# Low-rank output matmuls with 128 weight columns, both halves of the activations at once

## The diff under test

A low-rank matmul loads 128 weight columns, the 32 of this tile and, unused, those that follow; the tile of weights is padded by 96 columns for the last one. It takes the high and the low activations of an image as 256 moving columns, so there are two matmuls per tile f in place of four. The sums of the high and the low activations then stand side by side in PSUM, for both images in partitions 0 to 31. ScalarE copies the first sum to a new SBUF tile, VectorE adds the second, and project and low_part read the tile in place of PSUM. VectorE does its additions after 10 of the 16 products of the warp that stood ahead of low_part. TensorE's down(0) waits for the additions of the iteration before.

```diff
-        cuts_now = np.cumsum([0, 2 * N_IA, F, 2 * N_OA, 2 * D]).tolist()
+        cuts_now = np.cumsum([0, 2 * N_IA, F, 2 * N_OA + 96, 2 * D]).tolist()
...
+        low_sum = sb("low_sum", [128, 2 * T])
...
+        low_by = low_ps[:, :].rearrange("p (k s t) -> p k s t", k=2, s=2)
...
+                def sum_low():
+
+                    for k in range(2):
+                        dve.wait_ge(low_copy, i * 2 + 2)
+                        now = low_sum[k * 64:k * 64 + 32, k * T:(k + 1) * T]
+                        v.tensor_tensor(now, now, low_by[0:32, k, 1], ALU.add).then_inc(low_sum_ready, 1)
...
                 if ahead:
-                    products(0, 0, 0, 16, w + 1)
+                    products(0, 0, 0, 10, w + 1)
                 if ffn:
-                    low_part(low_o, low_ps, low_o_hi, low_o_ready)
+                    sum_low()
+                if ahead:
+                    products(0, 0, 10, 16, w + 1)
+                if ffn:
+                    low_part(low_o, low_sum, low_o_hi, low_o_ready)
...
-                def project(out, ps, filled, ready):
-
-                    act.wait_ge(filled, i + 1)
+                def project(out, ps, filled, ready, per=1):
+
                     for k in range(2):
+                        act.wait_ge(filled, i * per + (1 + k * (per - 1)))
...
                 if ffn:
-                    project(low_o, low_ps, low_o_ps, low_o_hi)
+                    act.wait_ge(low_o_ps, i + 1)
+                    for k in range(2):
+                        s.activation(low_sum[k * 64:k * 64 + 32, k * T:(k + 1) * T], low_by[0:32, k, 0], ACT.Copy).then_inc(low_copy, 1)
+                    project(low_o, low_sum, low_sum_ready, low_o_hi, 2)
...
                     if f == 0:
                         ge(pe, x2_ready, i * 2)
+                        ge(pe, low_sum_ready, i * 2)
...
                     for k in range(2):
-                        for hs in range(2):
-                            low = t.matmul(low_ps[k * 64:k * 64 + 2 * R, images(k)], ewoaT[:, k, f, :], hidden_parts[:, hs, f % RING, k * T:(k + 1) * T],
-                                           start=(first and hs == 0), stop=(end and hs == 1))
+                        at = (k * FT + f) * 2 * R
+                        low = t.matmul(low_by[:, k], oa_now[:, at:at + 128], hidden_parts[:, :, f % RING, k * T:(k + 1) * T],
+                                       start=(first and k == 0), stop=(end and k == 1))
```

More of the change, by code:

```diff
@@ L99, in build @@
         ewibT = ib_now
-        ewoaT = oa_now.rearrange("p (k t c) -> p k t c", k=2, t=FT)
+        ewoaT = oa_now[:, 0:2 * N_OA].rearrange("p (k t c) -> p k t c", k=2, t=FT)
         ewobT = ob_now.rearrange("p (s d) -> p s d", s=2)
@@ L235, in build @@
         low_o_hi = sem("low_o_hi")
+        low_copy = sem("low_copy")
+        low_sum_ready = sem("low_sum_ready")
         low_o_ready = sem("low_o_ready")
```

## What the kernel has to compute

```python
hidden_i = jax.nn.relu(hidden_i)                       # 2048 wide
hidden_o = jnp.einsum('bsf,df->bsd', hidden_i, wo)
hidden_o += ALPHA * jnp.einsum('bsr,dr->bsd', jnp.einsum('bsf,rf->bsr', hidden_i, common_wo_a), common_wo_b)
hidden_o += _expert_lora(hidden_i, expert_ids, experts_wo_a, experts_wo_b)   # rank 16, one expert per image
...
x = x + _L0_cond_ref(x, fside_Bx2_0, condB_angle)      # warp: bilinear gather
x = x + _L1_cond_ref(x, itok_B_0_7, ...)               # the block above
x = x + _L2_cond_ref(x, ..., itok_B_0_2)               # masked softmax pooling
x = x + _L3_cond_ref(x, itok_B_0_8, ...)               # adapter and layer norm
```

## The kernel as it stood

| | |
|---|---|
| time, median of 3 | 2321.6 us (2320.87 to 2323.15) |
| profiled execution | 2322.0 us, span 2320.3 us |
| TensorE matmuls (PE) | 2184.1 us busy, 94% |
| TensorE weight loads (PEld) | 1399.8 us, 60% |
| VectorE (DVE) | 1965.9 us, 85% |
| ScalarE (ACT) | 881.5 us, 38% |
| GpSimd (POOL) | 964.5 us, 42% |
| low-rank output matmuls, L1359 | 2048 of 128x32 weights, 128 columns, 225 ns each |

### One profiled run, no edit

How to read it: one execution, slowest core, us unless ns; L and a number is a source line. 1 busy time by engine, 2 the same in 40 slices (tenths; PEclk the granted TensorE clock), 3 DMA queues, 4 the chain that set the end, 5 groups by cost and what they waited for, 6 DMA issues and landing times.

```text
span 2320.3 us, 54177 instructions
## 1 busy us (share of the span) xinstructions
PE 2184.1 (94%) x15422; PEld 1399.8 (60%) x15422; DVE 1965.9 (85%) x6594; ACT 881.5 (38%) x2292; POOL 964.5 (42%) x1062
## 2 busy tenths in 40 slices
PE   7898999999999999999999999999999999999996
PEld 4565566665666566566666666566656656566663
DVE  7367799998989898998989899898989899899943
ACT  1213344433434343334434334344434434344431
POOL 3314344544435444444444345444443454444201
PEclk6557999999999999999999999999999999999997
DMA  8763545565656555665566555655665556554322
GB/s 192 169 166 83 123 131 132 128 148 128 136 129 153 132 127 127 136 140 126 129 151 144 127 121 133 137 135 119 151 143 130 132 120 145 128 138 113 97 71 64
DMA packets 338986, 303.58 MB, mean 131 GB/s; under 512 B 191390, under 2 KB 260200, under 8 KB 337622
## 3 DMA queue, kind: packets, MB, share of 16 engines
q1 hardware_dynamic: 294518, 184.32, 34.1%
q0 software_dynamic: 42496, 109.09, 20.4%
q10 hardware_dynamic: 1632, 6.29, 0.8%
HBM read 273.73 MB, written 65.70 MB: 146 GB/s over the span
## 4 chain that ended last, share of the span: by engine, by line
DVE 52%; PE 26%; issue 12%; DVEq 6%; SPq 3%; DMA 1%; ACT 0%; POOL 0%; POOLq 0%; ACTq 0%
DVE work L840 18%; PE bank L1328 8%; PE bank L1365 7%; DVE work L853 4%; DVE work L854 4%; DVE work L852 4%; DVEq L836 2%; DVE work L871 2%; DVEq L825 2%; DVE work L796 2%; DVE warp_sum L867 2%; PE bank L1237 2%; DVE hidden_parts L900 2%; DVE y L945 1%; DVE xs L875 1%
## 5 line engine op out<-in xcount | busy, mean ns | idle before, releaser
L1328 PE MATMUL bank<-x1T,wiT 128*128 128x256 f16 x6144 | 763.1, 276 | 0.6 <-ACT hidden_parts L1155 0.6
L571 POOL DMA_INDIRECT work<-strips,gather_now x512 | 696.6, 1360 | 158.9 <-issue 136.4
L1365 PE MATMUL bank<-woT,hidden_parts 128*128 128x512 f16 x3072 | 755.2, 382 | 0.0
L840 DVE TENSOR_TENSOR work<-work 128x72 f32<-128x72 f32 x4096 | 682.2, 282 | 65.8 <-issue 39.5
L1328 PEld LDWEIGHTS bank<-x1T,wiT 128*128 128x128 f16 x6144 | 603.8, 99 | 145.9 <-issue 50.4
L1153 ACT ACTIVATE hidden<-bank 128x256 f32<-128x256 f32 x512 | 195.9, 383 | 717.1 <-PE bank L1335 522.8
L1365 PEld LDWEIGHTS bank<-woT,hidden_parts 128*128 128x128 f16 x3072 | 259.2, 98 | 298.4 <-issue 5.1
L567 POOL TENSOR_TENSOR gather_now<-group_now,no_offset 128x8 int32<-128x8 int32 x64 | 30.5, 477 | 830.8 <-DVE work L840 772.3
L900 DVE TENSOR_TENSOR hidden_parts<-hidden,hidden_parts 128x512 f16<-128x512 f32 x256 | 176.6, 690 | 29.6 <-ACT hidden_parts L1155 14.0
L1155 ACT ACTIVATE hidden_parts<-bank 128x256 f16<-128x256 f32 x512 | 194.1, 379 | 0.0
L1359 PE MATMUL bank<-hidden_parts,experts 128*32 128x128 f16 x2048 | 150.2, 225 | 0.0
(11 more groups left out here) (190 smaller groups left out, 2515.6 us busy)
## 6 DMA issues: line engine op xcount, KB each, us to landing
strips<-in_x_dram SPq DMA_DIRECT2D x64, 532.0 KB
lw<-in_L_cond_W_dram SPq DMA_DIRECT2D x128, 256.0 KB, 3.5
xs<-in_x_dram SPq DMA_DIRECT2D x64, 256.0 KB, 2.7
experts<-ib_dram SPq DMA_DIRECT2D x64, 256.0 KB
gamma_b<-in_L_cond_gamma_dram SPq DMA_DIRECT2D x64, 256.0 KB, 4.7
x<-in_L_cond_beta_dram POOLq DMA_DIRECT2D x64, 256.0 KB, 6.4
out_dram<-y SPq DMA_DIRECT2D x64, 256.0 KB, 2.1
work<-strips,gather_now POOLq DMA_INDIRECT x512
```

The costliest lines, as they stand in the source:

```text
L571: g.indirect_dma_start(out=win[:, k, gi, :], out_offset=None, in_=flat, in_offset=bass.IndirectOffsetOnAxis(at, 0)).then_inc(gathered[k], 16)
L840: last = v.tensor_tensor(prods[:, :, :, j, :, row].rearrange("p a b g -> p g b a"), seen, wx.unsqueeze(2).broadcast_to([128, NG, TAPS, TAP ...
L1328: t.matmul(b[:, 0:2 * T], wiT[:, ws, m, tile(f)], x1T[:, xs_, m, :], start=(m == 0 and ws + xs_ == 0), stop=False)
L1365: last = t.matmul(down_ps[k][:, :], hidden_parts[:, hs, f % RING, k * T:(k + 1) * T], woT[:, ws, f, :], start=(first and n == 0), stop=False)
```

## Expected

No single engine was taken to bound the kernel: VectorE (52% of the chain) and TensorE (26%) pace each other. TensorE's saving of 23 us less 15 us of additions gave 8 us off, 2314 us, range 2288 to 2338.

## On the chip

Run time went up by 1.2%.

The changed kernel takes 2351.61 us (median of 6 runs, 2347.78 to 2353.36) beside 2322.15 us for the kernel before: a ratio of 1.0125, 95% interval 1.0112 to 1.0138, so 29 us slower.

What follows compares the result with a forecast made beforehand.

Steps and rivals of the forecast that it cites:

- The missing 0.09 us: TensorE's down loop: a step takes 1.62 us against 1.53 at the back-to-back rate; up to 46 us over 512 steps.
- A quarter to a third of it is on the path, and a little more, 23 us: Of up to 46 us TensorE time, 12 to 16 us saved, plus shorter VectorE waits for TensorE: 23 us off.
- Two additions on VectorE, 15 us: Two more 32x128 additions per image pair, 19 us over 32 iterations if always on the path; counted as 15 us.
- ScalarE's two further copies, and its wait for VectorE's sum, should not be seen: ScalarE's added work and wait lie behind products that VectorE runs anyway; no time was added for them.
- only the additions count, 2341 us: VectorE paces the whole loop, or the 0.09 us is the wait's cost and stays: 2341 us; chance of slower 0.31.

## Looking back

### Why the prediction was wrong

The forecast was 2314 us, 8 us faster; the kernel became 29 us slower, 2351.6 us. The main cause is the path that the change puts behind the matmuls to add the two half sums. Taken out, with the 128-column matmuls kept, the kernel takes 2312.3 us; put behind the old matmuls, it brings the kernel before to 2358.0 us. It costs 38 us, in two parts. About 21 us go when the end of ScalarE's loop is taken away: ScalarE must wait for VectorE's additions and comes late to it. About 17 us stay then, and fit the 17.5 us that VectorE's additions take. TensorE's saving gives back 9. Of the forecast's error of some 37 us, 21 are thus a term that it put at nothing, 14 a saving that it took too high, and 2 the additions.

- **"The missing 0.09 us is the weight load that doesn't overlap when the form changes, not the wait ahead of it": right about the form.** With 128x128 weights throughout, a step of the down loop takes 1.51 us in place of 1.62 with the same wait ahead of it, and with four matmuls of 128 moving columns it still takes 1.51 us. TensorE's busy time fell from 2184.1 to 2136.8 us. The Trainium skill, TensorEngine Tiling (Array Packing), Key Properties, says that changing the tiling mode drains TensorE. The trace fits that, at 0.11 us for each step with its pair of changes; whether those 0.11 us are a drain or a weight load, it doesn't show.
- **"A quarter to a third of it is on the path, and a little more, 23 us": too much.** With the 128-column matmuls and without the sum's path, the kernel took 0.9963 of the time before, 8.6 us less. TensorE's share of the chain of work that ended last would alone have made it 12 to 16 us; the rest was to come from shorter waits of VectorE for TensorE, and they hardly changed in that run (the three longest, ahead of y, x and neg_max, from 58.8 to 56.1 us). TensorE's three waits for VectorE (for x, xs and low_i) rose from 79.8 to 126.2 us instead. The share that an engine has in the chain that ended last isn't what a saving on it is worth: once TensorE is faster, VectorE ends the next wait, and part of the share goes over to it (TensorE's fell from 26% to 17% there, VectorE's rose from 52% to 59%).
- **"Two additions on VectorE, 15 us": about right.** They take 274 ns each, 17.5 us for 64. With ScalarE's loop written out, which takes the other part away, the changed kernel took 2329.8 us, and without the sum's path 2312.3 us: 17.5 us apart (9 to 25 us by the two intervals). With the loop kept and ScalarE's wait moved behind its end it took 2326.3 us, 14 us more than without the path. So most of the additions is on the path; no run took them out and left ScalarE's copies in.
- **"ScalarE's two further copies, and its wait for VectorE's sum, should not be seen": the step that failed.** It cost 21 us. Within most iterations the step holds: ScalarE waits some 1.7 us for the sum (55.6 us in 32 iterations) and low_i, the low-rank sums of the block's input half that TensorE needs early in the next iteration, is still in time. But 5 times ScalarE goes back to the start of its loop, and there it stands still with nothing to wait for. Before, that began when the low_o sums had been read from PSUM, took 2.4 to 2.9 us, and lay beside TensorE's work on low_i. Behind the wait for VectorE's sum it begins 2.2 to 2.7 us later and takes 4.0 to 4.9 us; at the first of the five ends, VectorE waits 2.83 us for low_i and TensorE 3.21 us behind it. With the loop written out, the changed kernel is at 1.0036 of the one before in place of 1.0125; with the loop kept, but ScalarE's wait for the sum moved behind the loop's end, at 1.0022. Writing out the loop of the kernel before changed nothing that could be measured (0.9994). The waits alone show too little: VectorE's wait for low_i went from 2.7 to 13.8 us, 11 us, where the runs show 21 (the two intervals allow 12 to 29).

```profile
DVE low_i L890 <- ACT low_i L1138: 2.7, 2, 2.0
...
DVE low_i L894 <- ACT low_i L1153: 13.8, 6, 2.8
```

- **The way to the other side, "only the additions count, 2341 us", named VectorE's pace rightly**, was 11 us short, and missed ScalarE's part too. One row of the kernel before pointed at it: ScalarE idle 13.2 us in 5 times ahead of its first instruction of an iteration (lb_now), with "issue" as what ended it; the prediction did not use it, as it cost nothing there.

The Trainium skill, Runtime: NRT & Kernel Launch, Instruction fetch mechanics, says that a taken branch whose target isn't in the window being held makes the engine wait until the target's page is fetched by DMA. The trace agrees: the stand-still is seen at the 5 ends at which the loop goes back, and is gone where the loop is written out. At each of the five, in the kernel before and in the changed one, one packet of an instruction queue (q14) is moved within the stand-still, and ScalarE's next instruction starts 1.8 to 2.3 us behind it. That queue has 206 packets in both kernels and 189 where only ScalarE's loop is written out.

What makes the stand-still longer when it begins later is shown in part. Longer bodies are excluded: with the same instructions and an earlier start it was 2.35 to 2.69 us. The added 2 us lie ahead of that instruction packet: it is moved 0.4 to 1.0 us after the stand-still begins in the kernel before and 0.4 to 0.8 us with the wait moved, but 2.1 to 3.0 us in the changed kernel. In the changed kernel the load of the experts' weights had been issued 1 to 2 us before the stand-still (at 711.34 us, ScalarE's last work ending at 712.65), and 136 to 250 packets of its queue (q1) are moved ahead of the instruction packet; in the other two kernels none are. That this load holds the instruction packet up fits all fifteen ends, but no run moved the load alone, so it is not shown.

### What to carry to other kernels

A wait that is put in front of a loop's end is priced with the engine's stand-still there, which a profile lists as idle time that nothing ended ("issue") before the first instruction of the body. It costs nothing as long as it lies beside other work, and comes into the open when the engine arrives late. Put a dependency on the latest engine behind the loop's end, or write the loop out; here the one gave back 24 of 29 us and the other 21. And where two engines wait for each other, don't price a saving on one by its share of the chain (here a sixth of it reached the end), but price an addition on the later one nearly in full.

### What was not expected of the hardware

- The end of ScalarE's loop takes 2.4 to 2.9 us when it is reached early and 4.0 to 4.9 us when it is reached 2.2 to 2.7 us later (5.2 to 5.9 us in the kernel with the old matmuls and the sum's path). The part behind the instruction packet is the same, 1.8 to 2.3 us; the part ahead of it grows.
- Four matmuls of 128 moving columns run as fast as two of 256 once the weights have 128 columns (1.51 us per step both times), though each loads its weights anew: the number of weight loads was free here, the change of form was not.
